# Moving the self product's bias row next to the filter product's bias row in a graph network kernel

### Which function is being tuned?

```
h = relu(layernorm(x))
ef = ssp(gauss(edge_weight) @ Wf1 + bf1) @ Wf2 + bf2      # filter, per edge
agg = segment_sum((h @ W_lin.T)[src] * ef, dst)
x = x + ssp(agg @ Wm1 + bm1) @ Wm2 + bm2                  # per node
h = relu(layernorm(x))
out = h @ W_self.T + b_self                               # self product
neigh = h[dst] @ W_neigh.T + b_neigh
x = x + out + segment_sum(neigh, src) / max(count(src), 1)
```

### What does the change do?

The bias row of the self product is no longer issued by the product itself. In step s, between the product wlin and the filter product, TensorE now issues filter 2's bias row (quad s-1, partitions 0 to 2) and straight behind it the bias row of the self product of the next step (quad s-10, partitions 64 to 66). So that the three parts of the bias and the ones are there too, a constant that picks the parts is written on both halves of the partitions (its length is unchanged). The wait for `n_hn` moves with the row, ahead of the filter row; the wait of the filter product on su (`e_soft`) now stands behind the rows; the self product waits only for nhT, and its waits on the shared bank go with the row.

```diff
-                    def product(q, ps, left, weights_, b, has_left, used, done):
+                    def bias_row(ps, b, at):
+                        nc.tensor.matmul(ps[:], ones3[at:at + 3, :], bias3[at:at + 3, b, :], start=True, stop=False)
+
+                    def product(q, ps, left, weights_, b, has_left, used, done, biased=False):
 
                         pe.wait_ge(has_left, q + 1)
-                        wait_used(pe, used, q, 1)
-                        if b is not None:
-                            nc.tensor.matmul(ps[:], ones3[0:3, :], bias3[0:3, b, :], start=True, stop=False)
+                        if not biased:
+                            wait_used(pe, used, q, 1)
+                            if b is not None:
+                                bias_row(ps, b, 0)
...
                         if there(s - 11):
-                            wait_used(pe, n_hn, s - 11, 1)
-                            if at_first(s - 11, 1):
-                                pe.wait_ge(n_x1, s - 10 + 1)
-                            product(s - 11, self_ps, nhT, wself, 2, n_hT, n_y, n_self)
+                            product(s - 11, self_ps, nhT, wself, 2, n_hT, n_y, n_self, biased=True)
...
                             product(s - 2, proj_ps, hT, wlin, None, e_hT, e_msg, e_proj)
+                        if there(s - 10):
+                            wait_used(pe, n_hn, s - 10, 1)
+                            if at_first(s - 10, 1):
+                                pe.wait_ge(n_x1, s - 9 + 1)
                         if there(s - 1):
-                            product(s - 1, filt_ps, su, wf2, 0, e_soft, e_filter_sb, e_filter)
+                            wait_used(pe, e_filter_sb, s - 1, 1)
+                            bias_row(filt_ps, 0, 0)
+                        if there(s - 10):
+                            bias_row(self_ps, 2, HALF)
+                        if there(s - 1):
+                            product(s - 1, filt_ps, su, wf2, 0, e_soft, e_filter_sb, e_filter, biased=True)
...
-    consts[:, 3 * P:3 * P + 3] = np.arange(P)[:, None] == np.arange(3)
+    consts[:, 3 * P:3 * P + 3] = np.arange(P)[:, None] % HALF == np.arange(3)
```

### What did one profiled run look like?

One profiled execution on the slowest core, in us unless ns is written; L12 is line 12 of the kernel. 1 busy time (PEld: TensorE's weight loads), 2 busy tenths in 40 slices (PEclk: granted clock), 3 DMA queues, 4 the chain that ended last, 5 costly groups with the idle time before them and its releaser, 6 DMA issues. The chain is left out here.

```text
span 1847.0 us, 49790 instructions
## 1 busy us (share of the span) xinstructions
PE 1657.1 (90%) x13156; PEld 1264.9 (68%) x13156; DVE 1480.1 (80%) x4720; ACT 1087.4 (59%) x2615; POOL 1125.1 (61%) x938
## 2 busy tenths in 40 slices
PE   2649678999999999999999999999999738988997
PEld 1223246777777777777777777777777528888997
DVE  8998646888888888888888888888888517777886
ACT  1007577877777777777777777777764203333333
POOL 5980144366666666666666666667654545665776
PEclk9769869999999999999999999999999859999999
DMA  2000025677777777777777776667666538999886
GB/s 82 0 0 1 22 77 146 181 207 211 224 212 218 212 220 220 211 210 218 218 209 211 213 202 191 189 194 199 196 178 181 152 109 258 271 273 269 249 224 173
DMA packets 293579, 333.96 MB, mean 181 GB/s; under 512 B 42220, under 2 KB 233710, under 8 KB 293486
## 3 DMA queue, kind: packets, MB, share of 16 engines
q1 hardware_dynamic: 216654, 255.35, 48.0%
q0 software_dynamic: 25088, 51.83, 10.0%
q10 hardware_dynamic: 51744, 25.70, 4.7%
HBM read 212.96 MB, written 119.75 MB: 180 GB/s over the span
## 5 line engine op out<-in xcount | busy, mean ns | idle before, releaser
L787 POOL DMA_INDIRECT xg<-in_x,srcs x392 | 416.5, 1063 | 396.7 <-issue 332.5
L798 POOL DMA_INDIRECT row_table<-row_out,posq x392 | 387.8, 989 | 168.7 <-issue 115.3
L1263 PE MATMUL psum<-bin_rows,bin_hot 128*128 128x129 f32 x2352 | 293.6, 283 | 46.7 <-DVE bin_hot L1236 46.4
L1263 PEld LDWEIGHTS psum<-bin_rows,bin_hot 128*128 128x128 f32 x2352 | 277.8, 196 | 62.6 <-DVE bin_hot L1236 31.7
L1236 DVE TENSOR_TENSOR bin_hot<-iota,bin_rel 128x1536 f32<-128x1536 f32 x98 | 175.5, 1791 | 5.3
L1126 PE MATMUL psum<-hwin,hotT 64*128 64x128 f32 x2352 | 165.6, 290 | 15.6 <-DMA hwin<-h_table 14.5
L1126 PEld LDWEIGHTS psum<-hwin,hotT 64*128 64x128 f32 x2352 | 146.4, 196 | 28.1 <-issue 13.3
L1030 ACT ACTIVATE xn<-xg,shift,rstd 128x128 f32<-128x128 f32 x392 | 161.0, 495 | 0.0
L1114 PE MATMUL psum<-hot,win 64*128 64x128 f32 x2352 | 158.4, 281 | 2.6 <-DVE hot L882 2.6
L1114 PEld LDWEIGHTS psum<-hot,win 64*128 64x128 f32 x2352 | 139.5, 188 | 14.7 <-DVE hot L882 3.2
L1092 PEld LDWEIGHTS psum<-wneigh,nhT 128*128 128x128 f32 x784 | 95.9, 192 | 70.3 <-issue 70.0
(11 more groups left out here) (174 smaller groups left out, 3707.1 us busy)
## 6 DMA issues: line engine op xcount, KB each, us to landing
bin_rows<-row_table SPq DMA_DIRECT2D x196, 195.0 KB, 3.2
win<-msg_table SPq DMA_DIRECT2D x392, 96.8 KB
hwin<-h_table SPq DMA_DIRECT2D x392, 96.0 KB
msg_table<-msgw SPq DMA_DIRECT2D x98, 258.0 KB
nx<-in_x_nodes SPq DMA_DIRECT2D x98, 256.0 KB
h_table<-h1s SPq DMA_DIRECT2D x98, 256.0 KB
y_table<-ys SPq DMA_DIRECT2D x61, 256.0 KB
out<-xg ACTq DMA_DIRECT2D x50, 256.0 KB, 3.8
```

Source lines behind the costliest of these rows:

```text
L787: nc.gpsimd.indirect_dma_start(out=xg[:, par, t, :], out_offset=None, in_=ins["x"], in_offset=bass.IndirectOffsetOnAxis(ap=srcs[:, par, t: ...
L798: nc.gpsimd.indirect_dma_start(out=row_dram, out_offset=bass.IndirectOffsetOnAxis(ap=posq[:, par, t:t + 1], axis=0), in_=row_out[:, par, t ...
L1263: last = nc.tensor.matmul(bank[2 * slot + b][:, h * MW:(h + 1) * MW], bin_hot[:, slot % 2, b, w, h * P:(h + 1) * P], bin_rows[:, slot, b, ...
```

### How fast was the old version?

| | us |
|---|---|
| median of 3 runs | 1851.3 (1849.31 to 1852.76) |
| the profiled execution, whole | 1849.3 |
| its span in the profile | 1847.0 |
| main pipeline, full steps | from about 383 to 1363, one each 12.26 |
| last part | about 1500 to 1847 |

### What happened to the run time?

New time over old: 0.9875, so faster.

| | us |
|---|---|
| before, median of 6 runs beside it | 1850.3 (1848.56 to 1852.79) |
| changed kernel, median of 6 runs | 1827.1 (1824.01 to 1832.43) |
| ratio | 0.9875, 95% interval 0.9861 to 0.9889 |
| profiled execution, whole | 1825.1 |
| its span | 1822.9 |

The kernel is 23 us faster, where 44.5 were forecast, and the time lies 10 us above the range. Start with the page of the changed kernel, its counterpart being.

A forecast was written before the change was run, and what follows sets the result against it. TensorE, busy 1077.00 of 1077.00 us from 313 to 1390 us, was taken as the bound. 89 x 0.51 = 45.4 us removed less 0.9 added gives 44.5; 1849.3 becomes 1804.8 profiled, median 1806.8 us (1802 to 1817).

The forecast's parts named there:

- other covers: Margins of edge rows (0.19 us left), SP's queue (counted nothing, upper bound about 4 us), GpSimd and ScalarE (over 3 us free).
- Rival 3: Another engine becomes the bound (SP's queue, VectorE or copy aggs): 1829 us if half is eaten, 1811 if SP alone; chance 0.07.
- the moved wait: Wait for n_hn, now ahead of both bias rows: h1s ends 0.38 to 0.53 us before the pair is due, cost nothing.
- (A): Theory set up for the experiments: SP's queue, with the y store in it, sets the pace and holds up h1s and TensorE.
- The row's price: Self product's bias row on TensorE costs 0.51 us: idle loader 0.17 ahead, 0.23 behind, next product's first matmul 377 ns, not 275.
- the second row: Bias row added beside the filter's on the other half of the partitions: 0.01 us each, 89 x 0.01 = 0.9 us.
- the step of 11.76: Full step from transposes to transposes of comb on TensorE: 12.26 - 0.50 = 11.76 us.
- Idle time before ys: VectorE's wait for wself before ys, 0.85 us and 0.59 in the fourth step, would shrink to 0.35 and 0.09.
- The cover called thin: VectorE's idle time before ys, 0.35 and 0.09 us left; without it a late h1s costs its lateness once a step.

The follow-up runs named there:

- experiment 1: Changed kernel with the store of y issued by ScalarE instead of SP: 1809.9 us; the kernel before with the same edit: 1850.0 us.
- experiment 2: Load of nx issued as two DMAs: changed kernel 1910.5 us, kernel before 1917.2 us, changed kernel with y store on ScalarE 1829.0 us.
- experiment 5: Kernel before with only the wait for n_hn moved ahead of the filter product, bias rows where they were: 1852.9 us, ratio 1.002.
- experiment 6: Changed kernel with y store on ScalarE, bias rows paired only from step 19 on, row and wait in old places earlier: 1809.7 us.
- experiment 7: Changed kernel with y store on ScalarE, VectorE making h1s ahead of the edge one-hots: 1827.9 us, ratio 0.9878.

### Why was the prediction wrong, step by step?

**The step that failed** is the one under other covers, where SP's queue was put at nothing in the sum, with an upper bound of 4 us: "SP's queue waits 34.6 us in the 78 steps from 400 to 1360, 0.44 a step, so it needs up to 11.8 us a step". The row is right; dividing it by all the steps is not, since it mixes steps with and without the y store. The same view of the kernel before, cut at 1040 us, first the stretch up to there:

```profile
SPq L81 <- DVE hotT L917: 10.5, 14, 1.5
```

and the stretch from there to 1360 us:

```profile
SPq L81 <- DVE hotT L917: 24.1, 23, 2.5
```

10.5 us in 52 steps is 0.20 a step, so SP needs up to 12.06 where y is stored; 24.1 in 26 steps is 0.92, so it needs 11.33 where y is kept. A step of 11.76 lies between the two. The step measured was 11.97 with the store, 0.09 below what SP's waits give (why it is below isn't known), and 11.78 without. The bound of 4 us for SP should have been 0.30 us for each step that stores y, 16 us in the 54 steps from transposes 7 to 61; 14.1 us are missing there. That it is SP's queue, experiments 1 and 2 show. Rival 3 named this bound and gave 1829 us for half of the saving eaten; the time was 1827, which is luck, as half was a round number and part of the loss is the start-up's. Its chance of 0.07 was too small, because it was judged from the same average.

**The second step that failed** is the moved wait at "cost nothing". For full steps it held (experiment 5: 12.257, unchanged). The margins were read from full steps and late ones only, and the price came from the start-up: 3.7 us in experiment 5, while the rows' saving in those steps wasn't had either.

**The ledger of the profiled execution.** Forecast 1804.8, measured 1825.1, 20.3 us short. Each number is the difference of transposes' starts in the two traces, against 0.50 us saved a step:

| stretch | saving forecast | saving had | missing |
|---|---|---|---|
| up to transposes 0 | 0 | 2.1 | -2.1 |
| 0 to 7, start-up | 3.5 | -1.5 | 5.0 |
| 7 to 54, SP the bound | 23.5 | 13.3 | 10.2 |
| 54 to 61, one long step | 3.5 | -0.4 | 3.9 |
| 61 to 87 | 13.0 | 12.4 | 0.6 |
| 87 to the end | 1.0 | -1.9 | 2.9 |

The rows are rounded and add up to 20.5. The first and the last row are no theory's: the stretch behind transposes 87 took 481.5 us before, and 474 to 487 in the kernels here. The long step, 15.41 us, is the SP theory in its worst case. Its rows:

```profile
945.50 0.39 SPq L706 DMA_DIRECT2D h_table<-h1s  x1
...
949.88 0.69 DVE L910 TENSOR_TENSOR h1s<-psum,bneigh 128x512 f32<-128x512 f32 x1 [1.50 <-DMA h_table<-h1s]
...
950.63 0.39 PE L1086 MATMUL psum<-bias,ones 3*128 3x512 bf16 x2 [2.00 <-DVE h1s L910]
950.94 1.16 PE L1096 MATMUL psum<-wf,su 128*128 128x128 f32 x8
951.94 0.69 PE L1102 MATMUL psum<-ident,xn 128*128 128x128 f32 x4
952.42 1.92 PE L1096 MATMUL psum<-wself,nhT 128*128 128x128 f32 x8
954.27 2.29 PE L1118 MATMUL psum<-hot,win 64*128 64x128 f32 x24
```

SP issued the store of h1s at 945.50, 13.26 us behind the one before (932.24), h1s waited for its end, TensorE stood still for 2.00 us, and then the self product's records took 1.92 us instead of 1.06 and the block sums 2.29 instead of 1.61. The windows show why:

```profile
945.00:951.00 6.00, 4.00 (x26) 2.75 (x25) 4.50 (x19) 4.38 (x11) 4.14 (x4) 1.00 0.93 268
951.00:957.00 6.00, 6.00 (x48) 5.43 (x47) 4.19 (x21) 1.59 (x3) 3.92 (x4) 0.72 0.66 188
957.00:963.00 6.00, 6.00 (x49) 4.24 (x49) 5.20 (x22) 3.88 (x9) 2.15 (x2) 1.00 0.85 251
```

The granted clock is 0.72 in the middle one, a mixture of the 2.4 and the 1.2 GHz level, behind a window in which TensorE was busy for 4.00 of 6.00 us. 2.00 us of waiting cost 3.65 in all. The six steps behind it, with y still stored, took 11.75 to 11.89 us: the stop had given SP's queue a lead again, which fits (A).

**What held.** The row's price of 0.51 us and its three parts; the pair at no more than 0.01 us for the second row; wself 0.43 behind the transposes of xn (forecast 0.44); the step of 11.76 wherever SP leaves room (11.76 to 11.78 in experiments 1 and 6, and most single steps there 11.75 or 11.78). Idle time before ys was forecast at 0.35 and, in one step of four, 0.09; in experiment 1 it is 0.35 to 0.39 in three steps and none in the fourth (710.25 to 745.45 us). The cover called thin, VectorE's, was thicker than it looked (experiment 7). With SP relieved, the time of 1809.9 is 3.1 us from the forecast, inside its range; that it is so close is in part luck, as in the profiled execution the start-up is 4.0 us longer than before and the stretch behind transposes 87 is 3.5 us shorter.

### What carries over to other kernels?

When a step gets shorter, ask of every queue how long its own step is, and take that from stretches in which it issues the same work: an average over stretches with and without one DMA gave 11.82 us where 12.06 and 11.33 stood, and the new step lay between them. A mean step can hide how it is made up as well: 11.96 was every step where TensorE set the pace, 11.97 a few long steps among short ones where SP did. A queue that only issues DMAs isn't in the page's busy shares; its slack is in its waits, and when these are gone it sets the pace. A wait that is moved has to be priced in the start-up and the end of a pipeline too, where steps are shorter and the engines stand differently to each other.

### What did the runs show of the hardware?

- Two bf16 rows of contraction 3 and 512 columns, on partitions 0 to 2 and 64 to 66 and in two banks: 0.39 us together, one alone 0.38 or 0.39; both on partitions 0 to 2: 0.60.
- Idle time of TensorE in a saturated stretch was followed by a granted clock of 0.72 over 6 us (1.2 GHz for part of it) four times: 2.00 us of it in the changed kernel, 2.12 and 2.04 in the changed kernel with nx in two and y on ScalarE, 2.18 in experiment 7, each time with 1.65 or 1.66 us lost beyond the wait. Waits of 1.65 and 1.58 us in full steps of the second of these kernels left the clock at 1.00. The length of the wait alone doesn't tell the cases apart: in the changed kernel 1.81 us in the start-up (released at 320.75) left 1.00 from 318 to 324 and from 324 to 330 us, while 1.66 us at 1381.03, behind the last full steps, were followed by 0.72 from 1381 to 1387 us. What does was not tested.
- One DMA more in each step of SP's loop left a gap of 3.4 to 4.3 us in front of an issue once a round of four steps, beyond its own 0.46 us, in both kernels. In the same kernels alone the queue of instructions moved 46 and 48 packets between 500 and 1000 us. With nx split and y issued by ScalarE, which leaves SP as many DMAs as in the changed kernel, there was neither. That the one causes the other was not tested.
- Two DMAs of 64 KB issued by SP took 1.08 to 1.12 us together, one of the same bytes 0.62.
